# Snake stage: all products to TensorE in 32x32 tiles, without a pairwise sum, and max(c, 1) read from the running sum

### Which function is being tuned?

```python
x = x + _L0_conv_ref(_gn(x), ...)
x = x + _L1_conv_ref(_gn(x), ...)
x = x + _L2_conv_ref(_gn(x), ...)
x = x + _L3_conv_ref(_gn(x), ...)      # the snake stage; x is (16, 32, 32, 32)

def _L3_conv_ref(x, w_off, b_off, g_gn_off, b_gn_off, w_dsc, b_dsc, g_gn, b_gn):
    K, CENTER = 9, 4
    off = conv2d(x, w_off, b_off, (1, 1), 'SAME')
    off = jnp.tanh(group_norm(off, g_gn_off, b_gn_off, K))
    y_off = off[:, :K]
    upper = jnp.cumsum(y_off[:, CENTER + 1:], axis=1)
    lower = jnp.flip(jnp.cumsum(jnp.flip(y_off[:, :CENTER], axis=1), axis=1), axis=1)
    y_off_new = jnp.concatenate([lower, jnp.zeros_like(y_off[:, :1]), upper], axis=1)
    # tap k of pixel (y, x) reads the image at (y + y_off_new[k], x + k - 4), clipped,
    # linear between two rows
    deformed = jax.vmap(samp)(x, y0i, y1i, x0i, x1i, wy, wx)
    out = conv2d(deformed, w_dsc, b_dsc, (K, 1), 'VALID')
    out = group_norm(out, g_gn, b_gn, w_dsc.shape[0] // 4)
    return jax.nn.relu(out)
```

### What was edited?

GpSimd's pairwise sum goes away. The products go to TensorE one by one, four products at a time, in 32x32 tiles: a set is now 16 matmuls, and the four row groups of a column go to four PSUM banks, which `join` adds. VectorE makes only the 28 products of a pass with m = 0 or 1 (`NEAR`); for m = 1 it reads max(c, 1) or min(c, -1) from the running sum in PSUM, so that no ramp is needed; the constant 1 that is too much is taken out by seven of 15 own operands, which multiply sums of two bends (`bows`, made by GpSimd) by negated weights. ScalarE makes the 12 ramps with m = 2 and 3, now in SBUF, and GpSimd multiplies them by the bends (`product`). The ring of products has 12 places, three running sums are held where there were two, the copy-out is of four banks in two instructions, and the preparations of the next images are moved.

```diff
-POINTS = [k for d in range(1, MID + 1) for k in (MID - d, MID + d)]
-ITEMS = [(3, 0), (5, 0), (2, 0), (6, 0), (2, 1), (1, 0), (6, 1), (7, 0), (1, 1), (1, 2), (0, 0), (7, 1), (7, 2), (8, 0),
-         (0, 1), (0, 2), (0, 3), (8, 1), (8, 2), (8, 3)]
-NI, NP = len(ITEMS), len(POINTS)
-NT = 2 * NI
+POINTS = [0, 2, 8, 3, 1, 7, 6, 5]
+NP = len(POINTS)
+FAR = lambda k: abs(k - MID)
+NEAR = [(k, m, e) for k in POINTS for m in range(min(FAR(k), 2)) for e in range(2)]
+BEYOND = [(k, m, e) for k in POINTS for m in range(2, FAR(k)) for e in range(2)]
+NN, NB = len(NEAR), len(BEYOND)
+NEAR_END = [max(n for n, t in enumerate(NEAR) if t[0] == k) + 1 for k in POINTS]
+BEYOND_END = [max([n for n, t in enumerate(BEYOND) if t[0] == k], default=-1) + 1 for k in POINTS]
+SETS = (("near", 0), ("near", 1), ("near", 2), ("beyond", 0), ("near", 3), ("near", 4), ("beyond", 1), ("near", 5),
+        ("near", 6), ("beyond", 2))
 PASSES = 2 * J
 ROWS = H // 2
-TERMS, SUMS, RAMPS, CUMS = 6, 6, 3, 2
-SIDE, CUM, RAMP, ACC = 0, 1, 3, 6
...
+TERMS, PRODUCTS, RAMPS, CUMS = 12, 8, 5, 3
+SIDE, CUM, ACC = 0, 1, 4
...
-OWN = ((0, 1), (2, 3), (4, 5), (6, 7), (8,))
+OWN = (((3, 0), (4, 0), (5, 0), (2, 0)), ((6, 0), (1, 0), (7, 0), (0, 0)), ((8, 0), (2, 1), (6, 1), (1, 1)),
+       ((7, 1), (0, 1), (8, 1)))
+OWN_AT = {0: 0, 2: 1, 4: 2, 6: 3}
...
-        y = t("y", [P, HW])
+        y = sums[:].rearrange("p c q -> p (c q)")
+        bows = t("bows", [P, 2, H, EPITCH])
         term = t("term", [P, TERMS, HALF])
-        isum = t("isum", [P, SUMS, HALF])
-        partial = t("partial", [P, 2, HALF])
+        ramp = t("ramp", [P, RAMPS, HALF])
+        product = spare[:, 0:PRODUCTS * HALF].rearrange("p (n x) -> p n x", x=HALF)
+        partial = t("partial", [P, G, HALF])
+        w_minus = spare[:, PRODUCTS * HALF:PRODUCTS * HALF + SNAKE * C].rearrange("p (k c) -> p k c", c=C)
...
             def accumulate(operands, first, last):
-                for q, (k, values) in enumerate(operands):
-                    for r in range(2):
-                        rows = slice(PARTIALS * r, PARTIALS * (r + 1))
-                        mm = pe.matmul(grid(ps[PARTIALS * q:PARTIALS * (q + 1), ACC + r, :]), w_dsc[rows, k, rows],
-                                       values(rows), start=first, stop=last, skip_group_check=True)
+                for q, (weights, values) in enumerate(operands):
+                    for g in range(G):
+                        rows = slice(C * g, C * g + C)
+                        mm = pe.matmul(grid(ps[C * q:C * q + C, ACC + g, :]), weights[rows], values[rows],
+                                       start=first, stop=last, skip_group_check=True)
                 return mm
             def terms(p, i):
-                pe.wait_ge(s_sum, START + p * NI + 2 * i + 2)
+                kind, n = SETS[i]
+                if kind == "near":
+                    pe.wait_ge(s_term, START + p * NN + 4 * (n + 1))
+                else:
+                    pe.wait_ge(s_product, START + p * NB + 4 * (n + 1))
                 if i == 0 and p:
                     pe.wait_ge(s_partial, START + 2 * p)
-                operands = [(ITEMS[n][0], lambda rows, b=(p * NI + n) % SUMS: grid(isum[rows, b, :]))
-                            for n in (2 * i, 2 * i + 1)]
-                accumulate(operands, i == 0, i == NI // 2 - 1).then_inc(s_used, 1)
+                operands = []
+                for at in range(4 * n, 4 * n + 4):
+                    if kind == "near":
+                        k, m, e = NEAR[at]
+                        operands.append(((w_minus if m and e else w_dsc)[:, k, :], grid(term[:, (p * NN + at) % TERMS, :])))
+                    else:
+                        operands.append((w_dsc[:, BEYOND[at][0], :], grid(product[:, (p * NB + at) % PRODUCTS, :])))
+                accumulate(operands, i == 0, i == len(SETS) - 1).then_inc(s_used if kind == "near" else s_taken, 1)
             def own_rows(p, o):
                 j, h = divmod(p, 2)
-                at = MID + ROWS * h
-                accumulate([(k, lambda rows, k=k: xe[rows, j, at:at + ROWS, k:k + W]) for k in OWN[o]], False, False)
+                pe.wait_ge(s_edge, START + 4 * (j + 1))
+                pe.wait_ge(s_bows, START + 2 * (j + 1))
+                operands = []
+                for k, bowed in OWN[o]:
+                    rows = bows[:, j % 2, ROWS * h:ROWS * h + ROWS] if bowed else xe[:, j, MID + ROWS * h:MID + ROWS * h + ROWS]
+                    operands.append(((w_minus if bowed else w_dsc)[:, k, :], rows[:, :, k:k + W]))
+                accumulate(operands, False, False).then_inc(s_own, 1)
...
             def join(p):
                 pe.wait_ge(s_partial, START + 2 * p + 2)
-                for r in range(2):
-                    mm = pe.matmul(ps[PARTIALS * r:PARTIALS * (r + 1), SIDE, :], stack[:], partial[:, r, :],
+                for g in range(G):
+                    mm = pe.matmul(ps[C * g:C * g + C, SIDE, :], stack[:], partial[:, g, :],
                                    start=True, stop=True, skip_group_check=True)
                 mm.then_inc(s_joined, 1)
...
+            pe.wait_ge(s_negated, START + 1)
             for p in range(PASSES):
                 j, h = divmod(p, 2)
...
+                for i in range(len(SETS)):
+                    for c in {2: (3, 4), 4: (5, 6), 6: (7,)}.get(i, ()):
+                        running_sum(p, c)
+                    if p + 1 < PASSES:
+                        for c in ({8: (0, 1), 9: (2,)} if h == 0 else {9: (0, 1)}).get(i, ()):
                             running_sum(p + 1, c)
...
                     terms(p, i)
...
+                    if i in OWN_AT:
+                        own_rows(p, OWN_AT[i])
...
             def copy_partial(p):
-                act.wait_ge(s_used, START + (p + 1) * (NI // 2))
+                act.wait_ge(s_used, START + (p + 1) * (NN // 4))
+                act.wait_ge(s_taken, START + (p + 1) * (NB // 4))
                 if p:
                     act.wait_ge(s_joined, START + p)
                 for r in range(2):
-                    nc.scalar.copy(partial[:, r, :], ps[:, ACC + r, :]).then_inc(s_partial, 1)
-            for h in range(2):
-                copy_raw(0, 0, h)
+                    at = slice(2 * r, 2 * r + 2)
+                    nc.scalar.copy(partial[:, at, :], ps[:, ACC + 2 * r:ACC + 2 * r + 2, :]).then_inc(s_partial, 1)
...
+            def ramps(p, k):
+                c = POINTS.index(k)
+                act.wait_ge(s_cum, START + p * NP + (c + 1))
+                act.wait_ge(s_term, START + p * NN + NEAR_END[c])
+                for n, (of, m, e) in enumerate(BEYOND):
+                    if of != k:
+                        continue
+                    q = p * NB + n
+                    if q >= RAMPS:
+                        act.wait_ge(s_product, START + q - RAMPS + 1)
+                    nc.scalar.activation(ramp[:, q % RAMPS, :], ps[:, CUM + (p * NP + c) % CUMS, :], ACT.Relu,
+                                         bias=minus[:, m:m + 1], scale=-1.0 if e else 1.0).then_inc(s_ramp, 1)
+            copy_raw(0, 0, 0)
+            normalise_e(1)
+            normalise_z(1)
+            normalise_e(2)
+            copy_raw(0, 0, 1)
...
+                if h == 0 and j:
+                    copy_raw(1, j - 1, 0)
+                if p:
+                    copy_partial(p - 1)
+                if h == 1 and j + 1 < J:
+                    copy_raw(0, j + 1, 1)
+                ramps(p, 0)
...
+            def both_bows(j):
+                pool.wait_ge(s_bend, START + 2 * (j + 1))
+                if j >= 2:
+                    pool.wait_ge(s_own, START + 2 * (j - 1) * len(OWN))
+                for half in range(2):
+                    at = MID + half * ROWS
+                    nc.gpsimd.tensor_tensor(bows[:, j % 2, half * ROWS:half * ROWS + ROWS], bend[:, j % 2, at:at + ROWS],
+                                            bend[:, j % 2, at - 2:at - 2 + ROWS], ALU.add).then_inc(s_bows, 1)
             extend(0)
...
+            for j in range(2):
+                if j:
+                    extend(1)
+                for half in range(2):
+                    slope(j, half)
+                for half in range(2):
+                    bow(j, half)
+                if j == 0:
+                    both_bows(0)
             for p in range(PASSES):
                 j, h = divmod(p, 2)
...
+                if j == 0:
+                    extend(2 + h)
+                    if h == 1:
+                        both_bows(1)
+                elif j + 1 < J:
+                    if h == 0:
+                        pool.wait_ge(s_term, START + p * NN)
+                        pool.wait_ge(s_product, START + p * NB)
+                        for half in range(2):
+                            slope(j + 1, half)
+                    bow(j + 1, h)
+                    if h == 1:
+                        both_bows(j + 1)
+                if h == 0 and j >= 2:
```

(134 more changed lines are left out.)

71 lines of the change are left out of this document (22 added, 49 removed).

### What did one profiled run look like?

The page is one execution under the profiler, slowest core; times in us unless marked ns, Lnnn a source line. Parts: engine busy times, 40 slices in busy tenths (PEclk is TensorE's granted clock), DMA queues, the critical chain, the costliest instruction groups (busy, mean ns, idle before and its releaser), DMA issues. The chain is left out here.

```text
span 1485.3 us, 30266 instructions
## 1 busy us (share of the span) xinstructions
PE 1221.3 (82%) x10795; PEld 505.9 (34%) x10814; DVE 1170.3 (79%) x3655; ACT 873.2 (59%) x1171; POOL 967.9 (65%) x737
## 2 busy tenths in 40 slices
PE   4798989988989889889878999958888667776775
PEld 1222222222222222222225666626656411111111
DVE  6999999999999999999996455562222358887886
ACT  2678888888888888888864344320000046676654
POOL 5699888888888898888970323320000059989886
PEclk8799999999999999999999999979999959899777
DMA  7111111112111211211114533310000030202001
GB/s 177 52 44 45 56 59 55 45 45 69 45 55 53 59 47 45 69 45 45 45 44 102 121 91 82 92 55 4 2 1 2 26 71 1 49 1 63 1 15 29
DMA packets 65894, 74.42 MB, mean 50 GB/s; under 512 B 17776, under 2 KB 55920, under 8 KB 65744
## 3 DMA queue, kind: packets, MB, share of 16 engines
q1 hardware_dynamic: 64544, 70.68, 17.6%
q10 hardware_dynamic: 1200, 1.82, 0.4%
HBM read 42.21 MB, written 2.62 MB: 30 GB/s over the span
## 5 line engine op out<-in xcount | busy, mean ns | idle before, releaser
L559 POOL TENSOR_SCALAR l_onehot<-l_ib,c_cols 128x512 bf16<-128x512 uint8 x248 | 384.8, 1565 | 8.5 <-DMA l_ib<-l_indices 8.5
L741 DVE CUSTOM_DVE_ANT_0 l_scored<-ps,l_gain 128x256 f32<-128x256 f32 x1024 | 373.5, 416 | 14.2 <-ACT l_gain L458 13.3
L458 ACT ACTIVATE l_gain<-ps 128x1024 f32<-128x1024 f32 (+1 forms) x320 | 272.4, 851 | 144.6 <-PE ps L301 144.3
L301 PE MATMUL ps<-l_ct_slot,l_res 32*128 32x512 f32 x2048 | 340.2, 607 | 0.0
L709 DVE FIND_INDEX8 l_idx<-l_top,l_scored 128x8 uint16<-128x1024 f32 (+1 forms) x320 | 326.4, 1020 | 0.0
L1976 POOL TENSOR_TENSOR l_isum<-l_term 128x512 f32<-128x512 f32 x160 | 204.6, 1307 | 40.0 <-DVE l_term L2080 24.0
L309 PE MATMUL ps<-l_onehot,l_cbp_slot 128*32 128x512 bf16 x3072 | 214.4, 387 | 9.1 <-DVE l_onehot L758 7.3
L296 PE MATMUL ps<-l_csq,l_row_slot 32*128 32x512 bf16 x1024 | 128.9, 394 | 83.6 <-DVE l_top L741 78.2
L1706 PE MATMUL ps<-l_isum,w_l_w_dsc 64*64 64x512 f32 x640 | 105.4, 723 | 63.1 <-POOL l_isum L1976 62.2
L1896 ACT ACTIVATE ps<-ps,w_l_minus 128x512 f32<-128x512 f32 x192 | 118.6, 661 | 49.5 <-DVE l_term L2086 34.7
L416 ACT ACTIVATE l_away<-l_ib,c_cols 128x1024 f16<-128x1024 uint8 x127 | 144.9, 1141 | 1.7 <-DMA l_ib<-l_indices 1.7
(11 more groups left out here) (218 smaller groups left out, 1609.3 us busy)
## 6 DMA issues: line engine op xcount, KB each, us to landing
l_ib<-l_indices SPq DMA_DIRECT2D x64, 512.0 KB, 3.8
l_xi<-l_xt SPq DMA_DIRECT2D x120, 128.0 KB
l_xi<-l_xz SPq DMA_DIRECT2D x36, 144.2 KB, 3.1
X<-in_x SPq DMA_DIRECT2D x16, 128.0 KB, 6.2
out<-X SPq DMA_DIRECT2D x16, 128.0 KB, 2.2
l_xr<-l_xt SPq DMA_DIRECT2D x30, 64.0 KB
l_ct<-in_codes_t SPq DMA_DIRECT2D x4, 448.0 KB, 10.9
l_ct_slot<-l_ct SPq DMA_DIRECT2D x7, 256.0 KB, 3.9
```

Source lines behind the costliest of these rows:

```text
L301: pe.matmul(ps[:, at + m, :], res[rows, i, P * tt:P * (tt + 1)], ct_slot[rows, par, :], start=False, stop=True, skip_group_check=True).the ...
L458: nc.scalar.activation(gain[:, at:at + len(tiles), :], ps[:, at:at + len(tiles), PAIRED:], ACT.Relu).then_inc(s_gain, 1)
L559: nc.gpsimd.tensor_scalar(spread(onehot[:, v % 2, g, 0, :]), low(v % 2, g, 1), iota[:, 0:1], None, ALU.is_equal).then_inc(s_near, 1)
L741: nc.vector.tensor_tensor_reduce(out=scored[:, (SLOTS * w + k) % 3, m * PAIRED:(m + 1) * PAIRED], in0=ps[:, at + m, :PAIRED], in1=gain[:, ...
```

### What were the times without the change?

| what | value |
|---|---|
| time, median of 3 (lowest, highest) | 1486.26 us (1485.53, 1491.66) |
| the profiled execution: own time, span | 1488.25 us, 1485.3 us |
| busy over the span: TensorE, VectorE, ScalarE, GpSimd | 82%, 79%, 59%, 65% |
| busy in 1250 to 1300 us: TensorE, VectorE, ScalarE, GpSimd | 34.90, 42.04, 33.69, 47.37 of 50 us |
| chain of waits: GpSimd's pairwise sum | 10% of the span |

### Faster or slower?

The kernel now needs 3.6% less time.

The kernel after takes 1433.92 us (median of 4, 1431.83 to 1434.49), the kernel before 1486.91 us in the same runs: a ratio of 0.9636 (95% interval 0.9612 to 0.9660), 53 us less. Before the snake stage nothing moved: up to 1204 us the busy times of the two traces agree within 10 us on every engine.

A forecast was written before the change was run, and what follows sets the result against it. The prediction took TensorE to bound each pass after the change: 21 + 8 + 2.4 us, 31.4 us at most, about 30.9 with overlap. That is 1.7 us less in each of eight passes, 14 us in all: 1472 us, range 1440 to 1500.

The forecast's parts named there:

- GpSimd bounded the pass: Snake stage before the change: GpSimd's 160 pairwise sums of 1307 ns take 26.1 us of each of eight passes; TensorE waits 62.2 us.
- TensorE becomes the bound: Snake stage after the change: TensorE bounds each pass, at 31.4 us at most and about 30.9 us with some overlap.
- VectorE, with 23 us a pass, bounds none: Snake stage: VectorE falls from 40 to 28 products, 19 us, plus about 4 us of statistics, and no longer bounds the pass.
- the 440 matmul records of a pass: TensorE in a snake pass: 220 matmuls or 440 records, 48 ns apart as in the earlier stage's 32x32 matmuls, take 21 us.
- The forecast of "faster": Whole kernel: faster by over 0.5% had chance 0.62, within 0.5% 0.18, slower 0.20.
- the same sum: TensorE's time in a snake pass: 21 us of records, some 8 us and about 2.4 us, 31.4 us at most.
- 8 us for running sums, convolutions and joins: TensorE in a snake pass: running sums, offset convolutions and joins add some 8 us by their busy time, part of it overlapped.
- 2.4 us at the copy-out: End of a snake pass: TensorE waits about 2.4 us for ScalarE to copy four banks, estimated from 0.59 us a bank.
- The counter-case: TensorE at its lower clock for longer or starting small tiles more slowly: a pass about 34.4 us, 1500 us in all.
- The case on the other side: Snake stage: if tiles start as fast as VectorE delivers, a pass falls to 27 us and the kernel to about 1441 us.

### Why was the prediction right in its direction and wrong in its size?

The main cause of the outcome: GpSimd's 20 pairwise sums, 26 us of each 32.6 us pass, are gone, and TensorE can take nearly four times as many matmuls because 16 tiles of 32x32 work side by side: a set of 16 f32 matmuls over 512 columns starts every 0.88 us. The pass fell from 32.6 to 25.6 us in the mean, and the kernel from 1486.9 to 1433.9 us. The prediction said 1472 us, with 1440 to 1500 us as its range.

- That GpSimd bounded the pass: right. In the chain of waits of the kernel before, from 1200 us on, its pairwise sum has 51.5%. With the pairwise sums kept and only half of the ramps taken away (max(c, 1) read from the running sum, more own operands), the kernel took 1503.3 us, 16 us more, so halving the ramps won nothing.
- That TensorE becomes the bound and VectorE, with 23 us a pass, bounds none: half right. Work for TensorE alone, 3.3 us a pass, made the kernel 20.7 us slower, where 26 us were expected of a bound. TensorE is nearly full in the passes with the next image's convolution (24.25 of 26 us busy) and in the last two. In the others it is busy 18.51 of 24 us; there 7.2 us more work for VectorE lengthened the pass by 5.7 to 6.7 us. What bounds each pass is not settled: 2.4 us less work for VectorE also shortened passes with a convolution, by 0.9 to 1.4 us.
- That the 440 matmul records of a pass (two to each f32 matmul) start 48 ns apart, 21 us of TensorE: this step failed. Within a set they start 27.5 ns apart, 12.1 us in all. The 48 ns came from an earlier stage's 32x32 matmuls on as many f32 columns at the same full clock. But that stage reads its operand transposed, at steps of 4 elements and more, and the snake stage reads rows of 32 elements that lie side by side. In bursts that differ in this alone, the mean record took 597 ns at step 1, 621 at step 2, 847 at step 3, 1080 at step 4 and 1128 at step 34. The kernel after with its operands read column by column took 1535.7 us. I took the price from a row that matched in tile, type and size, and didn't compare the access pattern.
- The forecast of "faster" was in part luck, for the 48 ns were wrong in a second way, which pulled the other way. They are the 3.0 us from the first to the last start of 64 records, divided by 64. But these records start in groups of 16 (the first 16 between 1174.9 and 1175.0 us), so only three of the four groups lie between these two starts. The whole burst takes 4.03 us:

```profile
1174.88 4.03 PE L1419 MATMUL ps<-l_columns,c_ident 32*32 32x512 f32 x64 [0.45 <-DVE l_columns L1501]
```

  That is 63 ns a record. With it the same sum gives 27.7 + 8 + 2.4 = 38.1 us a pass, far slower than before, and 38.1 us a pass is what the kernel with its operands read column by column took. Two errors of opposite sign left the forecast on the right side.
- The other terms: 8 us for running sums, convolutions and joins and 2.4 us at the copy-out. The copy of the four banks took 1.93 us. With 12.1 us in place of 21 the sum is 22.5 us a pass. Passes without a next image took 21.1 and 22.2 us; those with one took 26.2 to 27.8 us, and the mean was 25.6. The average hid that the convolutions lie in every other pass alone, and that the passes between them lengthen with work for VectorE. ScalarE's part in these was not tested. By the corrected rate alone I would have said about 1405 us, too low by 29; what the 3 us a pass are that this leaves is shown only in part.
- The counter-case, a longer stretch at the lower clock: it did not come. The granted clock from 1204 us on was 0.92 in the trace after, against 0.84 before, when TensorE waited more. The case on the other side, 27 us a pass and 1441 us "if the tiles start as fast as VectorE delivers", was nearest to what happened, at 25.6 us and 1433.9 us.
- A point that the prediction didn't see: the parts of the change need each other. With the products in 64x64 tiles the kernel took 1501.9 us, since TensorE is then full (47.31 of 50 us; 33.5 us a pass). With 24 ramps as before and small tiles it took 1505.9 us: the ramps had to lie in SBUF, where a VectorE product of two SBUF operands takes turns with GpSimd (976 ns in the mean instead of 680), and with most of GpSimd's products taken out it took 1466.5 us. Of these 39 us VectorE's products account for 22.6 us; the rest was not taken apart. Reading max(c, 1) straight from the running sum in PSUM avoids both the ramp and this collision.

The Trainium skill bears on the failed step. Its page "SBUF — State Buffer", in the section "Door 1: The DMA port swizzle", speaks of lines of 16 bytes in SBUF and of at least two hits in a line for the full rate. The trace agrees as far as that: step 2 of f32, two hits, is free (621 against 597 ns), and step 4, one hit, costs nearly double. The same passage gives 4 f32 as the step that is free; here the measured 1080 against 597 ns decides against it.

### What carries over to other kernels?

Before a duration is taken from another stage's row, compare how its operands are read as well as tile, type and size: an f32 moving operand (the one that streams through the tile) at a step of 4 elements nearly doubled the matmul. And take the price from the whole length of a burst: in a short one, where records start in groups, the distance from first to last start leaves a group out. Where an engine is bound by adding up operands for TensorE, 32x32 tiles with a bank for each row group can take them singly, if their elements are read side by side and if, as here, VectorE keeps one operand in PSUM while GpSimd reads SBUF. Add up a pass by its kind (with and without the side work), not by the mean, before naming the engine that will bound it; work that needs no freed bank can go behind the last set, under the copy-out: with the convolution issued in two parts instead of six, one of them there, the kernel took 1426.8 us.

### What did the runs show of the hardware?

- A moving operand's step: 597, 621, 847, 1080 and 1128 ns a record for steps of 1, 2, 3, 4 and 34 f32 elements in 32x32 tiles, and the same near-doubling from step 1 to 4 in 64x64 (595 to 1073 ns) and 128x128 tiles (610 to 1075 ns).
- A VectorE product of two SBUF operands took 674 to 2197 ns beside GpSimd's products, four of them 6.60 us while four of GpSimd's took 6.29 us; with GpSimd's products nearly gone the mean was 742 ns, and with VectorE making them itself 681 ns. A product with one operand in PSUM kept to 643 to 693 ns beside GpSimd. The Trainium skill, "SBUF — State Buffer", section "SBUF: two separate sides", says that such a VectorE operation and a GpSimd one that reads SBUF shut each other out for a whole instruction; the trace agrees: at 1317 us the first VectorE product, begun while one of GpSimd's ran, took 1.60 us and ended 0.55 us after that one did, and GpSimd's next took 1.71 us.
- TensorE's timeline shows a gap where the tile changes. A set behind a set starts after 0.88 us; where a 96x32 convolution followed a set, it began 1.07 us after the set did (1293.19 to 1294.26) or up to 1.60 us (1330.98 to 1332.58, where the set itself took 1.67 us instead of 1.14). No run measured this apart.

```profile
1293.19 1.14 PE L1710 MATMUL ps<-l_xpad,w_l_w_dsc 32*32 32x512 f32 x32
1294.26 1.08 PE L1684 MATMUL ps<-l_xi,w_l_w_off 96*32 96x512 f32 x8
...
1330.98 1.67 PE L1710 MATMUL ps<-l_xpad,w_l_w_dsc 32*32 32x512 f32 x32
1332.58 1.07 PE L1684 MATMUL ps<-l_xi,w_l_w_off 96*32 96x512 f32 x8
...
1334.11 1.14 PE L1710 MATMUL ps<-l_term,w_l_w_dsc 32*32 32x512 f32 x32
1334.99 0.84 PE L1710 MATMUL ps<-l_xe,w_l_w_dsc 32*32 32x512 f32 x4
```
